# Norms with transposed roots and squares first; attention heads with values behind the first scores and the first tile's residual in the last round

### Which function is being tuned?

```python
def _layernorm(x, axis=-1, eps=1e-05):
    m = jnp.mean(x, axis=axis, keepdims=True)
    v = jnp.var(x, axis=axis, keepdims=True)
    return (x - m) / jnp.sqrt(v + eps)
...
    x = x + jnp.tanh(g_xattn[0]) * _L0_xattn_ref(_layernorm(x, axis=-1), ctx_1024, ctx_1024, ...)
    x = x + jnp.tanh(g_ffn[0]) * _L0_ffn_ref(_layernorm(x, axis=-1), ...)
...
        h = x + _attention(_rmsnorm(x, g1), wq, wk, wv, wo)
        y = h + _moe(_rmsnorm(h, g2), w_router, wg, wu, wd)
```

### What does the change do?

In the norms the roots are spread by `transpose`; ScalarE does the squares of both streams ahead of the centred copies; GpSimd's bias comes one step later, behind the power; the residual's halves are centred as they come; the warming matmuls of both streams stand in stream 1 alone, twice as many. In the heads, keys of the first tile and queries come first, the second tile's keys one step later (multiplied by the head selection on GpSimd in place of ScalarE), and the values behind the first scores. The first tile is projected, and its residual added, in the last round. Six warming matmuls of each heads stage and the three of the rope projection go. At the start four loads share one semaphore.

```diff
-WARM_CENTRE, WARM_MEAN, WARM_PROJ, WARM_HEADS = 4, 4, 3, (1, 2, 3)
+WARM_CENTRE, WARM_MEAN, WARM_PROJ, WARM_HEADS = 8, 8, 3, (1, 2, 3)
...
                 for h in range(n // 2):
+                    if halves:
+                        pe.wait_ge(*c.next(after))
...
-            if second is None:
+            if second is None and s is streams[1]:
                 keep_warm(s, WARM_CENTRE)
...
-            if kind != "both":
+            if kind != "both" and s is streams[1]:
                 keep_warm(s, WARM_MEAN)
...
-                    mm = pe.matmul(bank[:, i * P:(i + 1) * P], s.col(1)[:, at + i:at + i + 1].to_broadcast([P, P]),
-                                   C("ident"), start=True, stop=True)
+                    mm = pe.transpose(bank[:, i * P:(i + 1) * P],
+                                      s.col(1)[:, at + i:at + i + 1].to_broadcast([P, P]), C("ident"))
...
                 a.activation(s.squares[:, part], frm, ACT.Square).then_inc(*c.give("squared"))
+            yield
             if kind != "rms":
                 for h in range(n):
                     copy = a.activation(s.un[:, h * T:(h + 1) * T], s.pieces[h], ACT.Copy)
                 copy.then_inc(*c.give("copied"))
-            yield
...
                  .then_inc(*c.give("rooted"))
+            yield
             if biased is not None:
                 x, bias = biased
                 g.tensor_scalar(x, x, bias, None, ALU.add).then_inc(*c.give("x_biased"))
             yield
-            yield
...
                 pe.matmul(SB[:, :], wq, xq, start=True, stop=True).then_inc(*c.give("proj_q"))
+                yield
                 pe.matmul(TP[:, 0:T], wk, xkv[:, T:], start=True, stop=True).then_inc(*c.give("proj_k"))
-                if both:
-                    pe.wait_ge(*c.next("normed"))
-                values(OY)
                 yield
...
-                values(SB)
-                pe.wait_ge(*c.next("normed"))
-                keep_warm(s, WARM_PROJ)
                 c.skip("turned", 2)
                 yield
...
+                if tile == 1 and pair == 0:
+                    pe.wait_ge(*c.next("k_late"))
...
+            def turn(tile):
+                for i in range(2 * tile, 2 * tile + 2):
+                    mm = pe.transpose(SA[:, i * P:(i + 1) * P], s.upd[:, i * P:(i + 1) * P], C("ident"))
+                mm.then_inc(*c.give("contextT"))
+
+            def project(tile):
+                half = slice(tile * T, (tile + 1) * T)
+                pe.wait_ge(*c.next("contextT_taken"))
+                pe.matmul((SB, TP)[tile][:, half], wo, s.qkr[:, half], start=True, stop=True, skip_group_check=True)\
+                  .then_inc(*c.give("projected"))
+
             for j in range(ROUNDS + 1):
                 if j < ROUNDS:
                     yield from scores(j // 2, j % 2)
                 else:
+                    turn(0)
                     yield from idle(3)
                 if j >= 1:
                     weigh(2 * j - 2)
+                else:
+                    if both:
+                        pe.wait_ge(*c.next("normed"))
+                    values(OY)
                 yield
                 if j >= 1:
                     transposes(2 * j - 1)
-                    keep_warm(s, WARM_HEADS[0])
+                    keep_warm(s, WARM_HEADS[0] if j < ROUNDS else 0)
                 yield
+                if j == ROUNDS:
+                    project(0)
                 if j >= 1:
-                    keep_warm(s, WARM_HEADS[1])
+                    keep_warm(s, WARM_HEADS[1] if j < ROUNDS else 0)
                     weigh(2 * j - 1)
                 yield
                 if j < ROUNDS:
                     transposes(2 * j)
-                    if j != 2:
+                    if j not in (0, 2):
                         keep_warm(s, WARM_HEADS[2])
                 yield
             c.skip("shifted", 2)
             pe.wait_ge(*c.next("context_normed"))
-            for i in range(PC):
-                mm = pe.transpose(TP[:, i * P:(i + 1) * P], s.upd[:, i * P:(i + 1) * P], C("ident"))
-            mm.then_inc(*c.give("contextT"))
-            yield
-            pe.wait_ge(*c.next("contextT_taken"))
-            pe.matmul(SA[:, :], wo, s.qkr[:, :], start=True, stop=True).then_inc(*c.give("projected"))
-            yield
+            turn(1)
+            yield
+            project(1)
+            yield
...
-                for h in range(4):
-                    a.activation(s.k4[:, h, BT:, :], s.TP[:, 0:T].rearrange("p (b k) -> p b k", k=SEQ), ACT.Identity,
-                                 bias=kbias[:, which, h:h + 1], scale=C("headsel")[:, h:h + 1])
-                values(s.OY)
+                a.activation(s.qk[:, T:PT], s.TP[:, 0:T], ACT.Identity, bias=kbias).then_inc(*c.give("k_copied"))
                 yield
...
+            keys = s.qk[:, T:PT].rearrange("p (b k) -> p b k", k=SEQ).unsqueeze(1).to_broadcast([P, 4, BT, SEQ])
+            g.tensor_tensor(s.k4[:, :, BT:, :], keys, C("headsel").unsqueeze(2).unsqueeze(3)
+                            .to_broadcast([P, 4, BT, SEQ]), ALU.mult).then_inc(*c.give("k_late"))
```

More of the change, by code:

```diff
@@ L74 @@
 LEVEL = -float(2.0 ** 100)
-WARM_CENTRE, WARM_MEAN, WARM_PROJ, WARM_HEADS = 4, 4, 3, (1, 2, 3)
+WARM_CENTRE, WARM_MEAN, WARM_PROJ, WARM_HEADS = 8, 8, 3, (1, 2, 3)
 NORM_SIGNALS = ["centred", "squared", "copied", "meansq", "stat", "rooted", "spread", "normed", "chain"]
 HEADS_SIGNALS = ["context", "contextT", "contextT_taken", "context_normed", "exped", "q_taken", "probsT",
-                 "probsT_taken", "proj_k", "proj_q", "proj_v", "projected", "k_heads", "scores", "shifted",
+                 "probsT_taken", "proj_k", "proj_q", "proj_v", "projected", "k_heads", "k_copied", "k_late", "scores", "shifted",
                  "v_blocks", "x_new", "x_biased", "h_new", "turned", "roped"]
@@ L149, in build @@
         bog = sb("bog", [P, 4])
-        kbias = sb("kbias", [P, 4, 4])
         cent2 = sb("cent2", [P, NE])
@@ L255, in build @@
         dma_const = sem("dma_const")
-        dma_vec = sem("dma_vec")
-        dma_w = {g: sem(f"dma_w_{g}") for g in ("early", "ff0", "mid", "late", "moe", "b2")}
+        dma_w = {g: sem(f"dma_w_{g}") for g in ("front", "mid", "moe", "b2")}
         dma_tile = [sem(f"dma_tile_{i}") for i in range(3)]
-        dma_mask = sem("dma_mask")
         dma_zero = sem("dma_zero")
@@ L296, in link, with norm_pe @@
             nc.vector.wait_ge(*c.next("chain"))
-        def norm_pe(s, c, kind, src, after=None, second=None):
+        def norm_pe(s, c, kind, src, after=None, second=None, halves=False):
             pe = nc.tensor
             n = PC if second is None else 2 * PC
-            if after is not None and kind != "rms":
+            if after is not None and kind != "rms" and not halves:
                 pe.wait_ge(*c.next(after))
@@ L308, in norm_pe @@
                       .then_inc(*c.give("centred"))
-            if second is None:
+            if second is None and s is streams[1]:
                 keep_warm(s, WARM_CENTRE)
             yield
-            stat = s.SA if second is not None else s.OY if kind == "both" else s.TP
+            stat = s.SA if second is not None else s.OY if kind == "both" else s.SB if kind == "rms" else s.TP
             if second is not None:
@@ L339, in norm_act @@
                 if kind == "rms":
-                    if h == 0:
-                        a.wait_ge(*c.next("h_new"))
+                    a.wait_ge(*c.next("h_new"))
                     frm = src[:, part]
@@ L377, in norm_dve @@
             yield
-            stat = s.SA if ctx_gb is not None else s.OY if kind == "both" else s.TP
+            stat = s.SA if ctx_gb is not None else s.OY if kind == "both" else s.SB if kind == "rms" else s.TP
             dve.wait_ge(*c.next("meansq"))
@@ L467, in scores @@
                     else:
-                        pe.wait_ge(*c.next("v_blocks"))
                         pe.wait_ge(*c.next("roped"))
@@ L495, in transposes @@
                 if k == 0 and rope is None:
-                    pe.wait_ge(*c.next("v_blocks"))
+                    pe.wait_ge(*c.next("k_copied"))
                 for b in range(BT):
@@ L503, in weigh @@
                 pe.wait_ge(*c.next("probsT_taken"))
+                if k == 0:
+                    pe.wait_ge(*c.next("v_blocks"))
                 if k == 4:
@@ L537, in heads_pe, with heads_act @@
             pe.wait_ge(*c.next("context_normed"))
-            for i in range(PC):
-                mm = pe.transpose(TP[:, i * P:(i + 1) * P], s.upd[:, i * P:(i + 1) * P], C("ident"))
-            mm.then_inc(*c.give("contextT"))
+            turn(1)
             yield
-            pe.wait_ge(*c.next("contextT_taken"))
-            pe.matmul(SA[:, :], wo, s.qkr[:, :], start=True, stop=True).then_inc(*c.give("projected"))
+            project(1)
             yield
-        def heads_act(s, c, which=None, qbias=None):
+        def heads_act(s, c, kbias=None, qbias=None):
```

(82 more changed lines are left out.)

### Where does the old version spend its time?

The page is one execution under the profiler, slowest core; times in us unless marked ns, Lnnn a source line. Parts: engine busy times, 40 slices in busy tenths (PEclk is TensorE's granted clock), DMA queues, the critical chain, the costliest instruction groups (busy, mean ns, idle before and its releaser), DMA issues.

```text
span 1234.7 us, 25843 instructions
## 1 busy us (share of the span) xinstructions
PE 1058.6 (86%) x10082; PEld 887.1 (72%) x10082; DVE 690.3 (56%) x1560; ACT 464.4 (38%) x1005; POOL 344.3 (28%) x312
## 2 busy tenths in 40 slices
PE   5998878988789988988896988979699889889794
PEld 4666766766679986877475777857699857867783
DVE  3734744537556747583663757466566546345462
ACT  2643625436333333332351233435233245154231
POOL 1021035020250733412122521221514272331422
PEclk9998977989989999999896989889799989589797
DMA  9100001000062340000000000000123130010132
GB/s 339 53 1 1 2 1 52 2 1 2 4 200 67 91 181 13 13 1 1 1 2 5 29 20 1 1 1 2 39 76 93 45 131 8 1 36 2 36 88 74
DMA packets 54038, 52.99 MB, mean 43 GB/s; under 512 B 6816, under 2 KB 49312, under 8 KB 53024
## 3 DMA queue, kind: packets, MB, share of 16 engines
q1 hardware_dynamic: 48800, 40.85, 10.2%
q0 software_dynamic: 5120, 10.50, 2.8%
HBM read 34.02 MB, written 17.30 MB: 42 GB/s over the span
## 4 chain that ended last, share of the span: by engine, by line
PE 72%; DVE 16%; POOL 5%; issue 4%; ACT 2%; DMA 1%; SPq 1%; DVEq 0%; POOLq 0%
PE bank L1568 12%; PE bank L1580 7%; PE bank L509 5%; PE bank L498 5%; PE bank L327 5%; PE bank L290 5%; PE bank L307 4%; PE bank L485 3%; POOL small L365 3%; PE bank L836 2%; DVE probs L1020 2%; PE bank L318 2%; PE bank L908 2%; PE bank L476 2%; DVE mx L1016 2%
## 5 line engine op out<-in xcount | busy, mean ns | idle before, releaser
L365 POOL TENSOR_TENSOR small<-small,neghalf 128x4 f32<-128x4 f32 x56 | 56.6, 1019 | 475.1 <-DVE small L387 320.0
L1568 PE MATMUL bank<-xTs,qx 128*128 128x128 f32 x1160 | 160.2, 286 | 10.1 <-DVE qx L1639 6.6
L1568 PEld LDWEIGHTS bank<-xTs,qx 128*128 128x128 f32 x1160 | 143.9, 197 | 22.4 <-issue 17.0
L1254 POOL DMA_INDIRECT yg<-ybuf,posi x80 | 78.6, 983 | 182.3 <-DMA ybuf<-otx 155.8
L663 DVE TENSOR_REDUCE mx<-bank 128x8 f32<-128x512 f32 x128 | 88.1, 689 | 59.6 <-PE bank L485 57.4
L1580 PE MATMUL bank<-wmoe,otx 128*128 x764 | 106.2, 276 | 4.6 <-DVE otx L1668 3.2
L580 ACT ACTIVATE probsT<-bank 128x512 f32<-128x512 f32 x128 | 73.5, 597 | 82.5 <-PE bank L498 79.5
L498 PE MATMUL bank<-csb,probs 128*128 128x128 f32 x512 | 80.7, 289 | 22.9 <-ACT probs L584 22.9
L1580 PEld LDWEIGHTS bank<-wmoe,otx 128*128 128x128 f32 x764 | 95.0, 192 | 5.8 <-issue 5.7
L1228 POOL DMA_INDIRECT xbuf<-rows,posi x80 | 79.9, 999 | 65.6 <-DVE ebi L1215 35.3
L290 PE MATMUL bank<-warm_x,warm_w 128*128 128x224 bf16 x588 | 96.0, 272 | 0.0
(11 more groups left out here) (266 smaller groups left out, 1944.8 us busy)
## 6 DMA issues: line engine op xcount, KB each, us to landing
ybuf<-otx SPq DMA_DIRECT2D x122, 64.0 KB
xblk<-xbuf SPq DMA_DIRECT2D x26, 256.0 KB
wmoe<-in_w_moe SPq DMA_DIRECT2D x3, 2048.0 KB, 10.1
wmoe<-in_w_moe SPq DMA_DIRECT2D x1, 3072.0 KB, 11.2
xbuf<-otx SPq DMA_DIRECT2D x2, 1472.0 KB, 20.4
wmoe<-in_w_moe SPq DMA_DIRECT2D x1, 1536.0 KB, 14.5
xbuf<-rows,posi POOLq DMA_INDIRECT x80, 2.2
yg<-ybuf,posi POOLq DMA_INDIRECT x80
```

What stands on the lines that cost most here:

```text
L365: g.tensor_tensor(s.col(1)[:, at:at + PC], s.col(0)[:, at:at + PC], neghalf[:, 0:PC], ALU.pow)\
L1254: nc.gpsimd.indirect_dma_start(yg[:, p % 2, k, i, :], None, ybuf[g].ap(), bass.IndirectOffsetOnAxis(ap=posi[g][:, j:j + 1], axis=0)).then_ ...
L1568: mm = pe.matmul(U[half][:, ch * P:(ch + 1) * P], w[:, 0:P], xTs[:, na % 3, :], start=True, stop=True)
```

### What were the times without the change?

| what | value |
|---|---|
| median of three runs | 1241.44 us (1232.58 to 1243.58) |
| span of the profiled execution | 1234.7 us |
| busy TensorE matmul / weight load | 1058.6 us (86%) / 887.1 us (72%) |
| busy VectorE / ScalarE / GpSimd | 690.3 us (56%) / 464.4 us (38%) / 344.3 us (28%) |
| chain that ended last, by engine | PE 72%; DVE 16%; POOL 5%; issue 4%; ACT 2%; DMA 1% |
| granted clock of TensorE in 40 slices, tenths | 9998977989989999999896989889799889989797 |

### What did the forecast say?

TensorE was taken to carry the chain, 72% of the span. Five terms of 25, 7, 10, 8 and 5 us sum to 55 us, taken as 45 because streams hide part of each other's waits: 1197 us, range 1172 to 1224.

### Did it help?

The kernel now needs 3.1% less time.

The change takes the median from 1239.58 us to 1200.10 us (four runs each): the ratio is 0.9694, interval 0.9652 to 0.9736, 39.5 us less. The profiled executions span 1234.7 us before and 1192.0 us after.

The account below looks back on a forecast made before the run.

Parts of the forecast that it names:

- Spreads of the norms' roots by transposes: In the norms, 4 transposes (0.44 us) replace 8 records (1.16 us); 0.45 us for each of 56 groups, 25 us.
- Values behind the first scores: In 16 heads stages, values fall into a stretch with the chain on VectorE and ScalarE: 17 us, counted as 10.
- Bias on GpSimd out of the way of the powers: In six norms, the bias stands 1.56 us between the two streams' powers: 9 us, counted as 5.
- First tile's projection moved from the tail into the last round: Half the output projection and its transposes leaves the tail: 1 us in each of 8 woven stages, 8 us.
- Fewer warming matmuls: Six fewer in each of 16 heads stages, three fewer in 4 rope stages: 10.5 us, counted as 7.
- The other side: One tenth of clock lost over half of TensorE's 889 us costs about 49 us, some 1246 us; slower by over 1%: 0.06.

### Why was the prediction right in its total and wrong in most of its terms?

The main cause of the measured 39 us is the place of the values: with the value projection alone put back ahead of the first scores, the changed kernel takes 1222 us in place of 1200 us, which is 22 us of the gain. On the kernel before with its roots spread by transposes, moving the values behind the first scores, in place of three warming matmuls, took 24 us off (1248 to 1224 us). Two things make the 22 us. The values leave the way to the first scores: 11.9 us of 70, in the sum over the eight heads stages in which two streams are woven. And they keep TensorE from standing idle for 2.9 us behind the first scores, after which its granted clock dropped to the lower level: when that wait was filled with matmuls that nobody reads, with the values still ahead, the time went from 1222 to 1211 us and the mean granted clock from 0.886 to 0.900.

This second half is no saving against the kernel before, which had the same wait and spent 176.1 us of the same eight stages from the first to the fourth scores, against 173.9 us in the changed kernel; it is a loss that the change would otherwise have brought (185.6 us with the values ahead, 188.0 us with transposes alone). What differs between the two kernels is TensorE's busy time, 1058.6 and 1018.3 us; its idle time (176 and 174 us) and its mean clock (0.904 and 0.902) are nearly the same. So the work taken off TensorE told in full, and it could because the clock held.

The norms' order alone took the kernel before from 1237 to 1229 us, about 10 us by the ratio of the runs. These parts were measured on different kernels, so that they and the 7 us of the transposes add up to 39 us may be chance.

- **Spreads of the norms' roots by transposes, 25 us forecast.** This step failed. The records halved as foreseen (448 to 224), but on the kernel before the transposes alone made it slower, 1247.6 against 1237.1 us, with the granted clock down from 0.904 to 0.872; within the change they are worth 7 us (1207 us with matmuls in their place), and the intervals of the two times overlap. The term was counted as TensorE work at a fixed clock. Within the change the spreads are busy for 30 us less than with matmuls (44.7 against 75.0 us), but the wait for GpSimd's powers in front of them is 7 us longer (21.6 against 14.7 us) and the lower clock level holds for about 17 us more (worked out from the mean clocks, 0.902 against 0.910). The Trainium skill, page "TensorE: Matmul & The Clock Gate", Part 4 (PE-mode transpose), says that a transpose "doesn't count as PE-busy the same way". By that rule transposes in place of matmuls would lower the clock, and the run with transposes alone agrees, 0.872 against 0.904. It does not single that rule out as the cause: the same run also left TensorE with 224 records fewer and with 27.9 in place of 18.7 us of waiting for GpSimd.
- **Values behind the first scores, 10 us forecast.** Right in mechanism, too small: 22 us. The forecast had the work moved into a wait, and 11.9 us of it are that; that the same wait, with transposes in the norms, costs the clock of the rounds behind it (11.7 us) was not in the sum.
- **Bias on GpSimd out of the way of the powers, 5 us forecast.** Mis-sized: the whole order of the norms, with the squares first and the warming matmuls gathered in one stream, measured about 10 us (interval of the ratio 0.9881 to 0.9953). In the chain one norm with the bias went from 8.73 to 7.24 us, about the 1.56 us of the bias; how much of the 10 us is the bias alone was not run.
- **First tile's projection moved from the tail into the last round, 8 us forecast.** This step failed: put back behind the last round, together with that round's warming matmuls, the time was 1195 us, no slower than 1200 us. In the second heads stage the stretch from the fourth scores to the next norm took 13.9 us before and 13.7 us after, with TensorE busy for 13.6 us of it before. The forecast took for granted a wait in the last round that was not there.
- **Fewer warming matmuls, 7 us forecast.** For those of the last round the run just told shows nothing gained. Those of the first round were not put back, since the values take their place there, and those of the rope projection had no run.
- **The other side, a lower granted clock through transposes and fewer warming matmuls.** A lower clock came, 0.872, in the run with transposes alone. Fewer warming matmuls were not run by themselves. The change carries its own remedy: the values fill most of the wait, and its clock is 0.902.

So the forecast of 1197 us met 1200 us because terms that were too large (25, 8 and 7 us) and terms that were too small (10 and 5 us) offset each other in part, and the 10 us taken off their sum of 55 us made up most of the rest. That the total came out is luck.

What stays open is how the clock is lost. With the wait of 2.85 to 2.87 us behind the first scores of the second heads stage, the granted clock from the first to the third scores was 0.87 in two kernels with matmul spreads (the kernel before, and that with the norms' order alone) and 0.65 and 0.64 in two with transposes (transposes alone, and the change with the values ahead). So the long stretch at the lower level came where the wait and the transposes stood together, and not with the wait alone. Why is not shown. Nor is a filled wait a sure remedy: with the values behind the first scores the same window had 1.00 in the changed kernel, but 0.78 with its spreads by matmul, and 0.79 with transposes and values alone on the kernel before. This last kernel took 1224 us at 0.888, so the rest of the change, which takes it to 1200 us, has a part in holding the clock too. Which piece of it, the norms' order or the second tile's keys one step later on GpSimd, was not separated. The centring by halves had no run of its own either. The first centring begins at 17.00 us in place of 16.25, but kernels in which the four loads did not share a semaphore began it anywhere from 15.54 to 16.87 us, so no cost of that is shown.

### What carries over to other kernels?

Price work taken off TensorE only together with the granted clock: look at the clock of the stretch behind it, not at the records saved. A TensorE wait at the start of a stage can cost twice, once as idle time and again as a slower clock for the work that follows (here it did so in the kernels with transposed spreads, and less in those with matmuls). So move real work into it, and where there is none, matmuls that nobody reads can pay. Before moving work into a later round to shorten a tail, read how busy the engine is in that round: where it is full, nothing is won by it.

### What did the runs show of the hardware that was not expected?

- Matmuls that nobody reads made a kernel faster: 22 more for each pair of streams behind the first scores, 1222 to 1211 us, and in the second heads stage the next round's scores took 1.12 us in place of 2.01.
- Taking records away made a kernel slower: 224 of TensorE's records fewer, 1237.1 to 1247.6 us, and the lower clock level (1.2 GHz) held for 26% of the span in place of 19%; matmuls in the slow stretch take close to twice the time (32 score records 2.01 us against 1.12 us).
